# A graph network kernel: the second norm in two halves of the nodes, and the first counts of the neighbour check between the copies of the key products

### What is the reference?

```python
h = jnp.maximum(_layernorm(x, axis=-1), 0.0)      # x: (8, 1024, 64)
x = x + _L1_gnn_ref(h, adj, ...)                  # 3 steps: effects = adj @ v; v = relu([v, effects] W1.T + b1) W2.T + b2
h = jnp.maximum(_layernorm(x, axis=-1), 0.0)      # the norm that the change splits
x = x + _L2_gnn_ref(h, adj, ...)

def gat_layer(x, graph, W, b):                    # for 8 heads, then once more for the output
    h = x @ W
    s = jnp.einsum('bnd,bmd->bnm', h, h) * graph
    s = jnp.where(s == 0.0, NEG_INF, s)
    a = jax.nn.softmax(s, axis=2)
    return jnp.einsum('bnm,bmd->bnd', a, h) + b
```

### What was edited?

The second norm is done for the tiles 0 to 3 and then 4 to 7, each with its own addition, statistics, square root, scaling, transposes (into two banks) and copy to `hT`. The last step of message passing finishes its first half of columns before the second, and the first `in_rows` stands among the sums of the second. The second `in_rows` stands behind the first block of distances. The transposes of `dinv` on TensorE, and the copy to `dinvT` on ScalarE, move from before the key products to behind the last distances. ScalarE copies `hT` ahead of `p1`. On VectorE one call of the neighbour check follows each of the four copies of key products, and a fifth stands before the last copy of the distances; before the change four calls stood between the last copy of key products and that copy. The distances' banks 0 and 1 change places. Counts of semaphores elsewhere follow from this. Cut to its core:

```diff
@@ new helpers for a norm in halves (i = 0, 1) @@
+        def half_statistics(eng, s, i, to, more):
+
+            nc.vector.tensor_tensor(to[:, half_tiles(i), :], xs[:, half_tiles(i), :], more, ALU.add)\
+                .then_inc(s["added"], 1)
+            eng.wait_ge(s["added"], i + 1)
+            for t in range(i * TT, (i + 1) * TT):
+                nc.vector.bn_stats(ln_six[:, t, :], to[:, t, :]).then_inc(s["stats"], 1)
+            eng.wait_ge(s["stats"], (i + 1) * TT)
+            for t in range(i * TT, (i + 1) * TT):
+                nc.vector.bn_aggr(ln_two[:, t, :], ln_six[:, t, :]).then_inc(s["var"], 1)
+
+        def half_rooted(eng, s, i):
+            eng.wait_ge(s["var"], (i + 1) * TT)
+            nc.scalar.activation(ln_std[:, half_tiles(i)], ln_two[:, half_tiles(i), 1], ACT.Sqrt,
+                                 bias=eps_col[:, :]).then_inc(s["rooted"], 1)
+
+        def half_normalised(eng, s, i, src, dst):
+            eng.wait_ge(s["var"], (i + 1) * TT)
+            mean = ln_two[:, half_tiles(i), 0].unsqueeze(2).to_broadcast([P, TT, F])
+            nc.vector.tensor_tensor(dst[:, half_tiles(i), :], src[:, half_tiles(i), :], mean, ALU.subtract)\
+                .then_inc(s["centred"], 1)
+            eng.wait_ge(s["rooted"], i + 1)
+            nc.vector.reciprocal(ln_std[:, half_tiles(i)], ln_std[:, half_tiles(i)]).then_inc(s["inverse"], 1)
+            eng.wait_ge(s["inverse"], i + 1)
+            eng.wait_ge(s["centred"], i + 1)
+            nc.vector.scalar_tensor_tensor(dst[:, half_tiles(i), :], dst[:, half_tiles(i), :], 0.0,
+                                           half_column(ln_std, i), ALU.max, ALU.mult).then_inc(s["normal"], 1)
+
+        def half_turned(eng, s, i, b, src):
+            eng.wait_ge(s["normal"], i + 1)
+            for tt in (2 * i, 2 * i + 1):
+                mm = transpose_pair(bank[b], src, tt)
+            mm.then_inc(s["turned"], 1)
+
+        def half_ready(eng, s, i, b, dst):
+            eng.wait_ge(s["turned"], i + 1)
+            nc.scalar.activation(dst[:, half_columns(i)], bank[b][:, half_columns(i)], ACT.Copy)\
+                .then_inc(s["ready"], 1)
...
@@ -1061,15 +1112,22 @@
                                                       anyb[:, q0:q1 - back, :], start=False,
                                                       stop=q1 == T and back == q1 - q0 - 1, skip_group_check=True)
                         mm.then_inc(v_["pos"], 1)
-                    for part in range(2):
-                        eng.wait_ge(v_["v"], 2 * step + part + 1)
-                        for a in range(2):
-                            mm = neighbour_sum(range(part * TT, (part + 1) * TT), a)
-                            if part == 1:
-                                mm.then_inc(v_["hid"], 1)
-                for a in range(2):
-                    eng.wait_ge(v_["hid_out"], 2 * (MAX_STEPS - 1) + a + 1)
-                    in_rows(hidT, w["w2t"], a)
+                    if step < MAX_STEPS - 1:
+                        for part in range(2):
+                            eng.wait_ge(v_["v"], 2 * step + part + 1)
+                            for a in range(2):
+                                mm = neighbour_sum(range(part * TT, (part + 1) * TT), a)
+                                if part == 1:
+                                    mm.then_inc(v_["hid"], 1)
+                    else:
+                        for part in range(2):
+                            eng.wait_ge(v_["v"], 2 * step + part + 1)
+                            mm = neighbour_sum(range(part * TT, (part + 1) * TT), 0)
+                        mm.then_inc(v_["hid"], 1)
+                        neighbour_sum(range(0, TT), 1)
+                        eng.wait_ge(v_["hid_out"], 2 * step + 1)
+                        in_rows(hidT, w["w2t"], 0)
+                        neighbour_sum(range(TT, T), 1).then_inc(v_["hid"], 1)
             @block.scalar
             def _(eng):
...
@@ -1170,6 +1228,7 @@
                   for i in range(2))
+        FAR_BANKS = (1, 0, 2, 3)
         WIDE = 4
         STEPS = BLOCKS // WIDE
         Pb, PT = (adjM[:, 4 * i:4 * i + 4, :].rearrange("p q n -> p (q n)").bitcast(fp32)
...
@@ -1191,7 +1250,7 @@
                             b0 = 8 * o + 2 * j
                             g0 = (q * 2 + par) * OCTS + o
                             r0 = par * HALF + b0 * ROWS
-                            mm = nc.tensor.matmul(bank[blk // 2][32 * j:32 * j + 32, at:at + 2 * cap],
+                            mm = nc.tensor.matmul(bank[FAR_BANKS[blk // 2]][32 * j:32 * j + 32, at:at + 2 * cap],
                                                   adjM[:, q, r0:r0 + 2 * ROWS], Sel[:, g0, 0:cap, 2 * j:2 * j + 2],
                                                   start=blk % 2 == 0 and q == 0, stop=blk % 2 == 1 and q == T - 1,
                                                   skip_group_check=True)
...
@@ -1199,25 +1258,28 @@
                         mm.then_inc(q_["far_p"], 1)
                 eng.wait_ge(v_["mask"], 2 * T)
                 eng.wait_ge(v_["chosen"], CAPS[0])
-                for blk in range(OCTS):
+                distances(0)
+                eng.wait_ge(v_["hid_out"], 2 * MAX_STEPS)
+                in_rows(hidT, w["w2t"], 1)
+                for blk in range(1, OCTS):
+                    distances(blk)
+                for i in range(2):
+                    half_turned(eng, m2_, i, 6 + i, hn)
+                eng.wait_ge(m2_["ready"], 2)
+                eng.wait_ge(v_["g_out"], 2)
+                for h in range(HEADS):
+                    if h >= 4:
+                        eng.wait_ge(q_["y_s"] if h % 2 == 0 else q_["y_v"], (h - 4) // 2 + 1)
+                    nc.tensor.matmul(bank[4 + h % 4], Gbd[:, h, :], hT[:, :], start=True, stop=True).then_inc(q_["y"], 1)
+                for blk in range(OCTS, 2 * OCTS):
                     distances(blk)
                 eng.wait_ge(v_["dinv"], 1)
+                eng.wait_ge(q_["y_v"], 3)
                 for j in range(T):
                     tt, par = divmod(j, 2)
                     mm = nc.tensor.matmul(bank[5][half(par), tt * P:(tt + 1) * P], dinv[:, j:j + 1].to_broadcast([P, F]),
                                           ident[:, :], start=True, stop=True)
                 mm.then_inc(v_["dinv_p"], 1)
-                ln_tensor(eng, ln, 6, 1)
-                eng.wait_ge(ln["ready"], 2)
-                eng.wait_ge(v_["g_out"], 2)
-                for h in range(HEADS):
-                    if h >= 4:
-                        eng.wait_ge(q_["y_s"] if h % 2 == 0 else q_["y_v"], (h - 4) // 2 + 1)
-                    if h == 1:
-                        eng.wait_ge(v_["dinv_s"], 1)
-                    nc.tensor.matmul(bank[4 + h % 4], Gbd[:, h, :], hT[:, :], start=True, stop=True).then_inc(q_["y"], 1)
-                for blk in range(OCTS, 2 * OCTS):
-                    distances(blk)
                 eng.wait_ge(q_["split1"], 1)
                 eng.wait_ge(q_["split2"], 1)
...
@@ -1225,11 +1287,15 @@
                 def gathered(u):
                     o, s = divmod(u, 3)
-                    if u < 4:
-                        eng.wait_ge(q_["far_s"] if u % 2 == 0 else q_["far_v"], u // 2 + 1)
+                    if u < 2:
+                        eng.wait_ge(q_["far_v"] if u == 0 else q_["far_s"], 1)
+                    elif u < 4:
+                        eng.wait_ge(q_["far_s"] if u == 2 else q_["far_v"], 2)
                     elif u == 4:
                         eng.wait_ge(q_["y_s"], HEADS // 2)
                         eng.wait_ge(q_["y_v"], HEADS // 2)
+                    elif u == 5:
+                        eng.wait_ge(v_["dinv_s"], 1)
                     elif u >= 6:
                         eng.wait_ge(q_["xc_s"] if u % 2 == 0 else q_["xc_v"], (u - 6) // 2 + 1)
                     (q0, q1), cap = SETS[s], CAPS[s]
...
@@ -1336,7 +1402,8 @@
             @block.scalar
             def _(eng):
-                ln_scalar(eng, ln, 1)
+                for i in range(2):
+                    half_rooted(eng, m2_, i)
                 nc.scalar.preload_act_table(ACT.Exp)
                 def far_out(k):
...
@@ -1344,11 +1411,9 @@
                     dst, src = far_to(k)
                     nc.scalar.activation(dst, src, ACT.Copy).then_inc(q_["far_s"], 1)
                 far_out(0)
-                eng.wait_ge(v_["dinv_p"], 1)
-                nc.scalar.activation(dinvT[:, :], bank[5], ACT.Copy).then_inc(v_["dinv_s"], 1)
-                eng.wait_ge(ln["normal"], 4)
+                for i in range(2):
+                    half_ready(eng, m2_, i, 6 + i, hT)
                 nc.scalar.activation(p1[:, :, :], hn[:, :, :], ACT.Copy).then_inc(q_["split1"], 1)
-                ln_transposed(eng, ln, 6, 1)
                 eng.wait_ge(q_["rest"], 1)
                 nc.scalar.activation(p2[:, :, :], xr[:, :, :], ACT.Copy).then_inc(q_["split2"], 1)
                 for h in range(0, HEADS, 2):
...
@@ -1356,6 +1421,8 @@
```

(48 more changed lines are left out.)

### Where does the old version spend its time?

How to read it: one execution, slowest core, us unless ns; L and a number is a source line. 1 busy time by engine, 2 the same in 40 slices (tenths; PEclk the granted TensorE clock), 3 DMA queues, 4 the chain that set the end, 5 groups by cost and what they waited for, 6 DMA issues and landing times.

```text
span 271.0 us, 6463 instructions; the slowest of 8 cores (263.6 to 271.0 us)
## 1 busy us (share of the span) xinstructions
PE 233.6 (86%) x2360; PEld 157.5 (58%) x2361; DVE 167.2 (62%) x430; ACT 115.3 (43%) x302; POOL 34.1 (13%) x64
## 2 busy tenths in 40 slices
PE   7969995999778989997997969996699968988782
PEld 7856353677678656673675758775422234457630
DVE  3677585568442999463697465988445468753522
ACT  2521530345122662334322378999255348660100
POOL 5510345566014000000000000000000000000000
PEclk9998698699856999997999998999989999999999
DMA  6997000000002940000000000000097000000001
GB/s 140 308 339 278 1 8 6 4 2 0 4 0 39 177 98 2 0 2 0 5 1 2 2 1 2 0 2 2 2 296 323 0 0 2 2 0 2 1 4 45
DMA packets 2058, 14.28 MB, mean 53 GB/s; under 512 B 224, under 2 KB 224, under 8 KB 736
## 3 DMA queue, kind: packets, MB, share of 16 engines
q1 hardware_dynamic: 1872, 11.64, 13.0%
q0 software_dynamic: 144, 2.10, 4.5%
HBM read 15.57 MB, written 0.26 MB: 58 GB/s over the span
## 4 chain that ended last, share of the span: by engine, by line
PE 43%; DVE 15%; issue 7%; ACT 4%; DVEq 0%; ACTq 0%
PE ps L1034 5%; PE ps L1582 4%; PE ps L1574 3%; DVE OT L1123 3%; PE ps L1218 3%; PE ps L1268 3%; PE ps L1285 3%; PE ps L1620 3%; PE ps L1240 3%; DVE picks L1710 3%; PE ps L219 3%; PE ps L1298 2%; PE ps L1020 2%; ACT adjM L1378 2%; DVE OT L213 2%
## 5 line engine op out<-in xcount | busy, mean ns | idle before, releaser
L1378 ACT ACTIVATE adjM<-ps,nmax 128x128 f32<-128x128 f32 x64 | 22.6, 374 | 0.0
L1034 PE MATMUL ps<-adjT,hn 128*64 128x256 f32 x192 | 21.4, 381 | 0.0
L1034 PEld LDWEIGHTS ps<-adjT,hn 128*64 128x64 f32 x192 | 13.5, 137 | 7.2 <-issue 0.7
L1693 DVE SCALAR_TENSOR_TENSOR picks<-picks 128x512 f32<-128x512 f32 x16 | 10.3, 689 | 9.6 <-ACT picks L1654 9.6
L1285 PE MATMUL ps<-ident,adjM 128*128 128x128 f32 x64 | 10.5, 288 | 5.3 <-DVE adjM L1460 5.3
L1654 ACT ACTIVATE picks<-ps,w_s 128x512 f32<-128x512 f32 x16 | 10.1, 684 | 11.4 <-PE ps L1582 11.4
L1240 PE MATMUL ps<-picks,p 128*64 128x376 bf16 (+1 forms) x192 | 14.8, 312 | 0.0
L1378 ACT ACTIVATION_READ_ACCUMULATOR adjM<-ps,nmax 128x1 f32 x64 | 13.8, 215 | 0.0
L416 POOL TENSOR_TENSOR dd<-dd,beta 128x640 f32<-128x640 f32 x8 | 10.9, 1371 | 22.2 <-DVE beta L879 12.5
L1240 PEld LDWEIGHTS ps<-picks,p 128*64 128x64 bf16 x192 | 10.6, 110 | 3.8 <-issue 0.3
L1452 DVE TENSOR_REDUCE nmax<-ps 128x4 f32<-128x512 f32 x16 | 10.9, 687 | 3.0 <-PE ps L1274 3.0
(11 more groups left out here) (318 smaller groups left out, 497.5 us busy)
## 6 DMA issues: line engine op xcount, KB each, us to landing
adjT<-adj_t SPq DMA_DIRECT2D x8, 1024.0 KB, 11.7
adj<-adj_n POOLq DMA_DIRECT2D x1, 2048.0 KB, 16.6
w_s<-w SPq DMA_DIRECT2D x1, 1701.0 KB, 22.0
w_s<-w SPq DMA_DIRECT2D x1, 704.5 KB, 7.8
w_s<-w SPq DMA_DIRECT2D x1, 257.0 KB, 3.4
xs<-x SPq DMA_DIRECT2D x1, 256.0 KB, 3.2
out<-adj SPq DMA_DIRECT2D x1, 256.0 KB, 2.8
```

The costliest lines, as they stand in the source:

```text
L1034: mm = nc.tensor.matmul(hid_in[a][half(par), :], hn[:, q, :], adjT[:, q, at:at + HALF // 2], start=False, stop=q == T - 1, skip_group_chec ...
L1378: nc.scalar.activation(Pb[:, s % 2, par, i, :], bank[2 * (s % 2) + par][:, i * COLS:(i + 1) * COLS], ACT.Exp, bias=top_g[:, s, par, i:i + ...
```

### How fast was the old version?

| | |
|---|---|
| median of 3 runs | 267.93 us (266.05 to 270.92) |
| span of the profiled execution, slowest core (core 0) | 271.0 us |
| spans of the other cores | 263.6 to 266.7 us |
| TensorE busy | 233.6 us (86%) |
| VectorE busy | 167.2 us (62%) |
| ScalarE busy | 115.3 us (43%) |
| chain that ended last | TensorE 43%, VectorE 15%, "issue" 7%, ScalarE 4% |
| granted TensorE clock, mean of core 0 / of core 3 | 0.930 / 0.967 |

### What happened to the run time?

The edit cost 1.4% of the run time.

| | before | changed |
|---|---|---|
| median of 5 runs | 268.27 us (266.05 to 273.08) | 271.44 us (268.5 to 282.72) |
| span of the profiled execution, slowest core | 271.0 us (core 0) | 269.8 us (core 5) |
| spans of the other cores | 263.6 to 266.7 us | 261.7 to 269.5 us |

The ratio of changed to before is 1.0143, 95% interval 1.0085 to 1.0201: 1.4% slower in this series. Executions in which the cores of one die ran clearly slower than those of the other at a lower clock, or that took over 1.5% more than the fastest of their kernel, are left out of every ratio here. Of the changed kernel two runs enter the ratio, 271.44 and 271.75 us, and in both the slowest core had a mean granted clock of 0.918 or 0.923, against 0.947 to 0.980 on the seven others. The granted clock is given as a share of TensorE's full speed.

What follows compares the result with a forecast made beforehand. The prediction took the time where the change acts as one chain alternating between engines. Its terms, -0.8 + 1.1 - 1.7 = -1.4 us, gave 266.4 us, range 264.2 to 268.2.

Steps and rivals of the forecast that it cites:

- key products 0.8 us sooner: After the second norm: ScalarE copies hT without dinvT and p1 ahead of it, so key products start 0.8 us earlier.
- the moved dinv products plus 1.1 us: Between distances and gathering: TensorE's turned dinv leaves the norm's idle time and stands on the path, adding 1.1 us.
- a 1.7 us wait for the neighbour check gone: During gathering: four of eight counts move earlier, VectorE is free at about 139, and TensorE's 1.70 us wait vanishes.
- the table load behind the second square root: On ScalarE in the norm: the second square root and the 1.28 us load behind it come at about 120.1, not 120.22.
- everything behind is unchanged and shifts with it: All stages behind the edited stretch: they stay as they were and move with the 1.4 us gain.
- Its way to the other side: Key products: thinner TensorE work in the norm brings more low clock, 1.7 us delay, later stages following, 268.3 us.

Runs made afterwards that it cites:

- eight filler products: Changed kernel plus 8 TensorE products of 128x128 on constants in the norm's idle time, into a bank nobody reads: median 264.96 us, ratio to before 0.9861.
- the norm part alone: Changed kernel with the neighbour check put back where it was, keeping the norm in halves, new copy order and late dinv: median 272.09 us beside 271.06 before.

### Why was the prediction wrong?

The prediction added up three terms for the stretch that is edited: key products 0.8 us sooner, the moved dinv products plus 1.1 us, and a 1.7 us wait for the neighbour check gone, in all 1.4 us less and 266.4 us (264.2 to 268.2). (The median it started from, 267.93 us, less 1.4 us is 266.5 us.) Measured were 271.44 us against 268.27 us, a ratio of 1.0143 (1.0085 to 1.0201).

**The three terms nearly held.** On a core at full clock the key products start 0.64 us sooner, the dinv products put 0.9 us (start to start) between distances and gathering, and the 1.70 us wait is gone. The 0.8 us were a little too many because the table load behind the second square root did not come 0.1 us sooner but 0.3 us later (11.50 us behind the start of the last neighbour sums, 11.20 before). From the last neighbour sums to the first turned neighbours the kernel before takes 33.61 us and the changed one 32.08 us: 1.5 us less, where 1.4 were named.

**The step that failed is "everything behind is unchanged and shifts with it".** It took the granted TensorE clock as given. In the changed kernel some cores fall to the low clock in the key products, and then again behind them. Two cores of one execution show what that costs. Both started the last neighbour sums at 104.2 us; the one that was low in the key products (8.60 us instead of 7.11) ended at 265.8 us, the other at 261.7 us. Of these 4.1 us, 1.5 had come by the first turned neighbours, 1.0 came in the attention steps and 1.6 from there to the end, with a low stretch in each. That is more than the 1.5 us which the edit saves. In its three traces the changed kernel took 161.3 to 161.7 us from the last sums to the end on the 8 cores low in the key products and 156.9 to 157.5 us on the 16 others; the kernel before took 158.6 to 162.0 us. So the low clock takes back, on the cores that it hits, what the edit gives, and leaves them about where the slower cores were before.

**The main cause of the measured 271.44 us is one such core in the run, at a mean clock of 0.918; the 268.27 us of before, by its time, is a run without one.** In the trace of the changed kernel the slowest core came to the last sums late, at 108.20 us, after a clock of 0.69 between 64 and 84 us in code that was not changed. It was then granted 0.92, 0.89 and 0.79 in the stretches with the key products, the first attention steps and the start of the output products, and ended at 269.8 us. A core of the kernel before with the same clocks up to 108 us kept 1.00 from there to 266 us and ended at 266.7 us, 3.1 us sooner in spite of the longer code. But another core of the kernel before, which was also low in the key products (8.76 us) and twice behind them, ended at 271.0 us. So such a core is not peculiar to the changed kernel, nor slower in it: where clocks are on record, cores at a mean clock of 0.930 or less took 269.1 to 271.3 us before, and 269.2 to 270.4 us in the changed kernel (without its run of 282.72 us, in which two cores were at 0.843 and 0.848).

**The sign of the 1.4% is a draw.** The kernel time is that of the slowest core, and that core differs from run to run. Runs of either kernel with a core at 0.930 or less take 270.6 us or more, those without 264 to 270 us. In the series that was predicted 4 of 5 runs of the changed kernel had such a core, among them both that enter the ratio; of the kernel before, whose clocks are not on record there, 2 of 5 times are above 270.6 us. Timed again unedited in two more series, the changed kernel had one in 5 of 12 runs, and the kernel before beside it in 19 of 34. The medians of all runs were then 266.81 and 269.56 us beside 271.06 and 271.08 us. Like compared with like in these two series, the medians are 271.8 us (5 runs) against 272.0 us (19) with such a core, and 266.6 us (7) against 268.1 us (15) without. So the change is not shown to be slower, and is if anything a little faster. A range of 4 us around the forecast did not allow for a spread of 7 us between runs of one kernel (266.06 to 272.92 us before).

**TensorE's idle time in the norm is what brings the low clock into the key products.** The norm in halves moved the 1.09 us of dinv products out of that idle time. From the start of the last sums to the first key product TensorE is idle for 2.0 us in the changed kernel, for 1.2 us with the dinv products put back there, and for 0.25 us with eight filler products; the key products start 14.2 us behind the last sums in all three. In four traces of kernels with the norm in halves (the changed kernel three times, the norm part alone once) the key products were slowed to 8.57 to 8.80 us from 7.11 on 12 of 32 cores; with filler or with the dinv products put back it was 0 of 16. In the second and third series of the changed kernel alone it was 4 of 16. Cores with the same past show it best. A core with the norm part alone and one with filler had the same low stretches up to 104 us and both started the last sums at 108.31 us: their key products took 8.80 and 7.10 us. A core of the changed kernel and one with the dinv products put back also had the same low stretches, to within 0.1 us, and both started at 102.42 us: 8.68 and 7.11 us.

Against the old norm the case is weaker. There 1 of 16 cores was low (the kernel before, and the check moved alone), but TensorE was idle for 1.8 to 1.9 us of 14.8 us, hardly less than 2.0 us: the dinv products ran in the gap, and the key products started 0.64 us later. Whether the 0.1 to 0.2 us of idle time or the earlier start raised the number of low cores is not shown. When a core arrives matters too: on all 12 cores the clock fell between 0.45 us ahead of the first key product and 0.62 us behind it, and cores of the same code that arrived at other times kept the full clock.

The Trainium skill ("TensorE: Matmul & The Clock Gate", Part 1: The HAM clock gate) says that a block which watches TensorE's activity halves its clock when the engine idles, and that it does so on a rhythm of its own, which does not start with the kernel. The traces agree with the halving (the granted clock is 0.50 in every low stretch) and with the rhythm (cores that run the same code up to 104 us have their low stretches at different times). Here the clock fell on an engine that had been idle for 2.0 us of 14.2 us, in waits of which the longest was 1.28 us.

**The prediction had named this mechanism and priced it too low.** Its way to the other side was more of the key products at the low clock, 1.7 us, 268.3 us, with later stages following. The 1.7 us were right for the key products (8.80 against 7.11 us). What it left unpriced are the low stretches behind: all 8 cores of the changed kernel that were low in the key products were low in the attention steps too (51.2 to 52.3 us to the first output product), and none of its 16 other cores was (50.1 to 50.3 us). Whether the first low stretch causes the later ones is not shown; they went together.

**The check was undervalued.** With the neighbour check moved alone the ratio was 0.9894 (0.9812 to 0.9976), though the stretch is only 1.8 us shorter. The 1.70 us wait had gone with a low stretch behind it as well: from the first turned neighbours to the first output product 7 of 8 cores took 51.2 us with it and none of 8 without it (50.1 to 50.3). With the norm part alone 0.8 us of the wait stayed, and all 8 cores took 51.0 to 51.3 us.

Still open: why a core that was low in the key products is low again later, and which stretches make up the slow cores of the kernel before, which had a core at 0.930 or less in over half of its runs although its key products were low on only 1 of 8 cores in its trace.

### What carries over to other kernels?

An idle stretch of TensorE that looks free can decide the clock of what follows: before moving small work out of it, ask what the engine's next long stretch will run at, and if the work has to go, try filler in the gap. Here eight filler products brought the key products back to 7.11 us on all 8 cores, and no run of 13 had a core at 0.930 or less, against 9 of 17 without filler. A wait that is removed can bring back more than its length, here 1.8 us in the stretch and about 1 us of low clock behind it on 7 of 8 cores. With eight cores, compare cores with the same clock history, ask in how many runs the slowest core had a low clock, and do not build on a 1% verdict from one series: three series of one kernel gave medians of 271.44, 266.81 and 269.56 us.

### What did the runs show of the hardware?

The low clock came here with short idle times. With waits of 0.77 and 1.28 us ahead of the key products, and TensorE idle for 2.0 of the 14.2 us from the last neighbour sums to them, the key products ran 1.5 to 1.7 us longer on 12 of 32 cores; with both waits filled they did so on none of 8, one of which had the same low stretches before as a core that was hit. Whether a core was hit went with when it arrived: all three cores with the norm in halves and no filler that started the last sums at 108.1 us or later, after a clock of 0.69 or 0.70 between 64 and 84 us, were low in the key products. None of the ten that started them at 104.8 to 106.5 us was, and of the 19 that started them earlier, 9 were.

Over all cores of all timed runs the span goes with the mean granted clock nearly in a line: for the 272 core runs of the kernel before it is 264.0 us at 0.960 and 2.0 us more for every 0.01 less. For the 96 of the changed kernel in the second and third series it is 263.1 us at 0.960.
